# Attention score tiles over two block distances and four keys, with one exponential per distance

**Profile.** One profiled execution on the slowest core, in us unless ns is written; L12 is line 12 of the kernel. 1 busy time (PEld: TensorE's weight loads), 2 busy tenths in 40 slices (PEclk: granted clock), 3 DMA queues, 4 the chain that ended last, 5 costly groups with the idle time before them and its releaser, 6 DMA issues.

```text
span 2573.7 us, 32155 instructions; the slowest of 8 cores (2564.2 to 2573.7 us)
## 1 busy us (share of the span) xinstructions
PE 2432.7 (95%) x13172; PEld 1187.6 (46%) x13172; DVE 750.7 (29%) x1117; ACT 368.9 (14%) x466; POOL 81.9 (3%) x159
## 2 busy tenths in 40 slices
PE   3898888898699999999999999999999999999999
PEld 2445556545534444444444444444444444444444
DVE  3633433335531240142125013311511240142013
ACT  4524445303300000000000000000000000000000
POOL 0000000000000000000000000000000000000000
PEclk9999999999899999999999999999999999999999
DMA  9401111451264334434433543444344434434415
GB/s 224 149 9 34 26 34 27 100 134 38 40 112 82 72 68 82 77 67 78 82 66 68 96 77 63 82 82 70 77 75 77 73 71 82 71 73 78 79 40 155
DMA packets 35423, 198.96 MB, mean 77 GB/s; under 512 B 4754, under 2 KB 5010, under 8 KB 17042
## 3 DMA queue, kind: packets, MB, share of 16 engines
q0 software_dynamic: 21440, 160.44, 34.5%
q1 hardware_dynamic: 13842, 36.48, 4.4%
HBM read 348.95 MB, written 8.39 MB: 139 GB/s over the span
## 4 chain that ended last, share of the span: by engine, by line
PE 88%; DVE 5%; DMA 3%; issue 3%; ACT 1%; DVEq 0%; SPq 0%; ACTq 0%
PE PS L707 47%; PE PS L725 23%; PE PS L498 4%; PE PS L607 3%; DMA AR<-x_perm 3%; PE PS L475 2%; PE PS L463 2%; PE PS L536 2%; PE PS L524 2%; PE PS L683 1%; DVE AR L811 1%; DVE AR L803 1%; DVE AR L1004 1%; PE PS L621 1%; PE PS L452 0%
## 5 line engine op out<-in xcount | busy, mean ns | idle before, releaser
L707 PE MATMUL PS<-AR 128*128 128x512 bf16 x5632 | 1219.4, 379 | 0.8 <-DVE AR L1004 0.8
L707 PEld LDWEIGHTS PS<-AR 128*128 128x128 bf16 x5632 | 550.7, 98 | 666.6 <-issue 4.7
L725 PE MATMUL PS<-AR 128*128 128x512 bf16 x2816 | 620.1, 379 | 3.5 <-DVE AR L1017 3.5
L1017 DVE TENSOR_TENSOR AR<-PS,AR 128x1024 bf16<-128x1024 f32 x88 | 107.8, 1225 | 1106.4 <-ACT AR L1152 1106.4
L725 PEld LDWEIGHTS PS<-AR 128*128 128x128 bf16 x2816 | 271.0, 98 | 337.8 <-issue 19.9
L1152 ACT ACTIVATE AR<-PS 128x1024 bf16<-128x1024 f32 x88 | 90.0, 1023 | 1671.7 <-PE PS L707 1671.7
L1029 DVE SCALAR_TENSOR_TENSOR AR<-PS,AR 128x512 f32<-128x512 f32 x256 | 191.7, 749 | 310.9 <-PE PS L725 310.9
L1087 ACT ACTIVATE AR<-PS,AR 128x896 bf16<-128x896 f32 (+7 forms) x196 | 149.3, 784 | 167.4 <-PE PS L524 160.2
L1004 DVE TENSOR_TENSOR AR<-PS,AR 128x1024 bf16<-128x1024 f32 x128 | 150.2, 1215 | 6.4 <-PE PS L683 6.4
L498 PE MATMUL PS<-AR 128*128 128x512 bf16 x512 | 133.5, 386 | 15.2 <-DVE AR L839 7.6
L607 PE MATMUL PS<-AR 128*128 128x512 bf16 x512 | 117.0, 391 | 3.3 <-DVE AR L867 2.2
(11 more groups left out here) (91 smaller groups left out, 735.5 us busy)
## 6 DMA issues: line engine op xcount, KB each, us to landing
AR<-wgu POOLq DMA_DIRECT2D x88, 1024.0 KB, 8.1
AR<-wdn POOLq DMA_DIRECT2D x32, 1408.0 KB, 9.9
AR<-x_perm SPq DMA_DIRECT2D x16, 1024.0 KB, 11.8
AR<-Wq POOLq DMA_DIRECT2D x16, 512.0 KB, 6.1
AR<-Wo POOLq DMA_DIRECT2D x4, 2048.0 KB, 17.0
AR<-x_perm SPq DMA_DIRECT2D x32, 256.0 KB, 3.4
out<-AR SPq DMA_DIRECT2D x32, 256.0 KB, 2.5
AR<-Wv POOLq DMA_DIRECT2D x2, 1024.0 KB, 20.2
```

What stands on the lines that cost most here:

```text
L707: ins = nc.tensor.matmul(ps[:, tc * 512:(tc + 1) * 512], GU[n % 3][:, w, hh, :], XG[:, hh * 1024 + tc * 512: hh * 1024 + tc * 512 + 512], ...
L725: ins = nc.tensor.matmul(BANK[4 + k % 4], APR[:, it * 1024 + tt * 128: it * 1024 + tt * 128 + 128], DN[m % 2][:, it, :], start=(it == 0), ...
L1017: ve.tensor_tensor(out=APR[:, cols], in0=psU, in1=APR[:, cols], op=ALU.mult).then_inc(apr_done, 1)
```

**Starting point.**

| what | before |
| --- | --- |
| time, median of 3 runs | 2573.64 us |
| profiled execution: time, span of the slowest core | 2575.37 us, 2573.7 us |
| TensorE busy, whole span | 2432.7 us (95%) |
| attention, 198 to 494 us: TensorE busy | 253.81 us of 296, granted clock 0.99 |
| attention: VectorE busy, ScalarE busy | 116.64 us, 149.31 us |
| exponentials of the score tiles | 196, 149.3 us |
| score matmuls of 128 columns | 965 |
| weighted-value matmuls of 129 columns | 965 |

**Reference program.**

```python
q, k = apply_rope(q), apply_rope(k)
scores = einsum('bhqd,bhkd->bhqk', q, k) / sqrt(128)
slopes = 2.0 ** (-8.0 * arange(1, 17) / 16)
scores = scores + slopes[:, None, None] * min(pos_k - pos_q, 0)
scores = where(pos_k > pos_q, -inf, scores)
out = einsum('bhqk,bhkd->bhqd', softmax(scores), v)
```

**Change tried.** A tile now covers two neighbouring distances d and d + 1 and up to four key blocks, so that one matmul multiplies a key block with the 256 query columns of both distances (128 where the second falls off the end, and where only one distance of a key set is left a tile holds all its keys). Each distance of a tile has its own exponential, over blocks that lie 256 columns apart, and the weighted values wait for each distance by itself. An output bank is opened by the first block that falls into it (`AV_FIRST`), with its wait there. By the program there are 156 tiles instead of 196, 546 score matmuls instead of 965, and 306 exponentials instead of 196; the weighted-value matmuls stay 965.

```diff
@@ -36,13 +36,25 @@
 
 def _key_tiles(h):
 
+
+
+    n_own = sum(1 for d in range(8) if _SLOPES[h] * max(256 * d - 127, 0) < 150.0)
+    n_oth = sum(1 for d in range(8) if _SLOPES[h] * (256 * d + 1) < 150.0)
     out = []
-    for d in range(8):
-        if _SLOPES[h] * max(256 * d - 127, 0) < 150.0:
-            out.append((0, d))
-        if _SLOPES[h] * (256 * d + 1) < 150.0:
-            out.append((8, d))
+    for d in range(0, 8, 2):
+        for kb, n in ((0, n_own), (8, n_oth)):
+            if n - d >= 2:
+                for m0 in range(0, 8 - d, 4):
+                    out.append((kb, d, 2, m0, min(m0 + 4, 8 - d)))
+            elif n - d == 1:
+                out.append((kb, d, 1, 0, 8 - d))
     return out
+
+
+def _keys_at(tile, dd):
+
+    kb, d, nd, m0, m1 = tile
+    return range(m0, min(m1, 8 - d - dd))
 
 
 def _f32(a):
@@ -121,7 +133,15 @@
 for _tiles in HEAD_TILES:
     T0.append(T0[-1] + len(_tiles))
 NT = T0[-1]
-TILES = [(i, kb, d) for i in range(NH) for kb, d in HEAD_TILES[i]]
+TILES = [(i, tile) for i in range(NH) for tile in HEAD_TILES[i]]
+EXPS = [0]
+for _i, _tile in TILES:
+    EXPS.append(EXPS[-1] + sum(1 for dd in range(_tile[2]) if len(_keys_at(_tile, dd))))
+AV_FIRST = {}
+for _t, (_i, _tile) in enumerate(TILES):
+    for _dd in range(_tile[2]):
+        for _m in _keys_at(_tile, _dd):
+            AV_FIRST.setdefault((_i, (_m + _tile[1] + _dd) // 3), (_t, _dd, _m))
 NQT = 4
 
 
@@ -507,37 +527,47 @@
                                  start=True, stop=True).then_inc(q_rot, 1)
 
         def scores(t):
-            i, kb, d = TILES[t]
+            i, (kb, d, nd, m0, m1) = TILES[t]
             kv = HEADS[i] // 4
+            masked = kb == 0 and d == 0
             if t == T0[i]:
                 te.wait_ge(q_done, 2 * (i + 1))
             if t >= 2:
-                te.wait_ge(p_exp, t - 1)
+                te.wait_ge(p_exp, EXPS[t - 1])
             sc = PS[t % 2]
-            if kb == 0 and d == 0:
-                for b in range(2):
-                    for j in range(4 * b, 4 * b + 4):
-                        nc.tensor.matmul(sc[:, j * 128:(j + 1) * 128], IDNB, TRI,
-                                         start=(j % 4 == 0), stop=False, skip_group_check=True)
-            for j in range(d, 8):
-                key = kv * 2048 + (kb + j - d) * 128
-                ins = nc.tensor.matmul(sc[:, (j - d) * 128:(j - d + 1) * 128], KT[:, key:key + 128],
-                                       QT[i % NQT][:, j * 128:(j + 1) * 128],
-                                       start=not (kb == 0 and d == 0), stop=True, skip_group_check=True)
+            if masked:
+                for m in range(m0, m1):
+                    at = (m - m0) * nd * 128
+                    nc.tensor.matmul(sc[:, at:at + 128], IDNB, TRI,
+                                     start=(at % 512 == 0), stop=False, skip_group_check=True)
+            for m in range(m0, m1):
+                at = (m - m0) * nd * 128
+                key = kv * 2048 + (kb + m) * 128
+                j = m + d
+                n = min(nd, 8 - j) * 128
+                ins = nc.tensor.matmul(sc[:, at:at + n], KT[:, key:key + 128],
+                                       QT[i % NQT][:, j * 128:j * 128 + n],
+                                       start=not masked, stop=True, skip_group_check=True)
             ins.then_inc(sc_done, 1)
 
         def weighted_values(t):
-            i, kb, d = TILES[t]
+            i, tile = TILES[t]
+            kb, d, nd, m0, m1 = tile
             kv = HEADS[i] // 4
-            te.wait_ge(p_exp, t + 1)
-            for j in range(d, 8):
-                if t == T0[i] and j % 3 == 0 and i >= 1:
-                    te.wait_ge(o_norm, 3 * (i - 1) + j // 3 + 1)
-                ins = nc.tensor.matmul(BANK[4 + j // 3][:, (j % 3) * 129:(j % 3) * 129 + 129],
-                                       PSB[t % 4][:, (j - d) * 128:(j - d + 1) * 128],
-                                       VA[:, kb + j - d, kv, 0:129],
-                                       start=(t == T0[i] and j % 3 == 0), stop=(t == T0[i + 1] - 1),
-                                       skip_group_check=True)
+            done = EXPS[t]
+            for dd in range(nd):
+                if len(_keys_at(tile, dd)):
+                    done += 1
+                    te.wait_ge(p_exp, done)
+                for m in _keys_at(tile, dd):
+                    j = m + d + dd
+                    first = (t, dd, m) == AV_FIRST[i, j // 3]
+                    if first and i >= 1:
+                        te.wait_ge(o_norm, 3 * (i - 1) + j // 3 + 1)
+                    at = ((m - m0) * nd + dd) * 128
+                    ins = nc.tensor.matmul(BANK[4 + j // 3][:, (j % 3) * 129:(j % 3) * 129 + 129],
+                                           PSB[t % 4][:, at:at + 128], VA[:, kb + m, kv, 0:129],
+                                           start=first, stop=(t == T0[i + 1] - 1), skip_group_check=True)
             ins.then_inc(av_done, 1)
 
         def turn_output(i):
@@ -1078,14 +1108,18 @@
 
         se.wait_ge(const_ld, NCONST)
         for t in range(NT):
-            i, kb, d = TILES[t]
-            col = HEADS[i] * 16 + kb + d
-            ncols = (8 - d) * 128
+            i, tile = TILES[t]
+            kb, d, nd, m0, m1 = tile
             se.wait_ge(sc_done, t + 1)
             if t >= 4:
                 se.wait_ge(av_done, t - 3)
-            se.activation(PSB[t % 4][:, 0:ncols], PS[t % 2][:, 0:ncols], AF.Exp,
-                          bias=ALIBI[:, col:col + 1], scale=C_SCALE).then_inc(p_exp, 1)
+            for dd in range(nd):
+                n = len(_keys_at(tile, dd))
+                col = HEADS[i] * 16 + kb + d + dd
+                src = PS[t % 2].rearrange("p (m e q) -> p m e q", e=nd, q=128)[:, 0:n, dd, :]
+                dst = PSB[t % 4].rearrange("p (m e q) -> p m e q", e=nd, q=128)[:, 0:n, dd, :]
+                if n:
+                    se.activation(dst, src, AF.Exp, bias=ALIBI[:, col:col + 1], scale=C_SCALE).then_inc(p_exp, 1)
 
         def rst(k, tt):
             return RST[:, 16 + 8 * k + tt:16 + 8 * k + tt + 1]
```

**Effect.** Run time stayed within half a per cent, up by 0.31%.

The changed kernel takes 2581.58 us against 2573.54 us (medians of eight executions each), a ratio of 1.0031 (95% interval 1.0018 to 1.0044): 8 us slower, just outside the forecast range of 2565 to 2580. On the chip of the three experiments further down, the granted clock of single pairs of cores fell in many executions, mostly in stages behind the change, so those runs are compared by the attention stretch of each core, which lies ahead of these stages.

What follows compares the result with a forecast made beforehand. The prediction took TensorE to bound the attention stretch; savings of 1.2 and 4 us against costs of 2 us (ScalarE slack) and 2 us (VectorE copies) made net -1 us: 2572 us, 2565 to 2580 in 8 of 10 cases.

Steps and rivals of the forecast that it cites:

- the wait at the head change: Weighted values waiting at a head change for VectorE's normalisation, which frees the output banks; the prediction had no term for it.
- where two parts meet in one step: Query projection in the attention stretch: with 1.1 parts a tile, TensorE waits out a VectorE copy, 2 us lost.
- The gain at the same place: First tile of a head: needs two of three output banks at once, saving 0.25 us 15 times, 4 us.
- The named way to slower: Attention stretch: doubled parts and ScalarE's queue lengthen TensorE's waits by a third, giving 2582 us; chance of slower 0.22.
- ScalarE, off the path: Exponentials in the attention stretch, 196 to 306: 29 us more for ScalarE, off the path, shorter slack costing about 2 us.
- The matmuls, a small term: Scores in the attention stretch: 419 merged matmuls save about 3 ns each, 1.2 us.

**Why the prediction was wrong.**

**The cause.** The change slowed the kernel by 8 us (2573.5 to 2581.6), and 5.9 of them lie in the attention stretch (296.5 to 302.3), because it renumbered the tiles by which the query projection is paced. With 156 tiles instead of 196 the rotation of a half head, a single matmul, fell between the old head's last and the next head's first weighted values at 7 of 15 head changes. VectorE then still had the copy and the cosine product of that half head ahead of the normalisation which frees the output banks, and TensorE had no four projection matmuls to work on meanwhile. TensorE's wait for the normalisation rose from 1.0 to 9.9 us. With the parts due one tile later and the tiles and exponentials of the change kept, the wait was 1.8 us and the stretch 289.3; with the old tiles kept and the parts due three tiles earlier, the wait was 11.3 us and the stretch 313.3. So the phase alone makes the loss of the stretch and takes it away.

**The step that failed: the wait at the head change, put at nothing.** The prediction saw that the pace changes (0.9 to 1.1 parts a tile) and priced one effect of it: where two parts meet in one step, TensorE waits out a VectorE copy, 2 us in all. That term came out about right. By the program two parts meet in nine steps, in two of them part 3 and its rotation, and there the rotation waits 1.08 us each time, as here:

```profile
252.67 1.03 PE L518 MATMUL PS<-AR 128*128 128x512 bf16 x4
254.78 0.38 PE L526 MATMUL PS<-AR 128*128 128x512 bf16 x1 [1.08 <-DVE AR L833]
```

What the new pace did elsewhere was left out: it also decides which part stands at the head change, and the wait of the weighted values for the normalisation there grew by 8.9 us (1.0 to 9.9). The sum had no term for this wait.

**The gain at the same place was too large.** For the first tile of a head it counted 4 us gained, since that tile now needs only two output banks at once. At the head changes shown the eight matmuls went from 1.07 to 0.98 us, 0.09 instead of the estimated 0.25, and fifteen times 0.09 is 1.4 us. The 8.9 us in front of them outweigh it.

**The named way to slower met the time by another road.** It gave 2582 us, from the waits before the rotation and the turning growing by a third from 22.7 us. They became 13.7 + 8.8 = 22.5 us: more before the rotation, less before the turning, so the match of the time is luck. By the program a head is turned in the step of a rotation 9 times instead of 14; with the parts one tile later it is 13 times, and the wait before the turning is back at 12.6 us. The rotation's wait goes by how much TensorE has to do between part 3 and the rotation while VectorE copies. In the changed kernel 12 of the 30 rotations had there only a weighted-value tile of at most three blocks and score matmuls without a mask; they waited 0.47 to 0.53 us, 6.1 us together, and the two in one step with part 3 had nothing there. With the parts one tile later it was 3 and none, and the waits fell from 13.7 to 6.4 us. Both are again the phase.

**ScalarE, off the path as forecast.** The 110 added exponentials were put at 29 us of its time and 2 us of the kernel's. They took 16.1 us (149.2 to 165.3), because the end of one overlaps the start of one that follows at once: two of 512 columns took 1.26 us together where one has a mean of 0.68.

```profile
473.54 1.26 ACT L1122 ACTIVATE AR<-PS,AR 128x512 bf16<-128x512 f32 x2 [0.31 <-PE PS L548]
```

TensorE's wait for it before the scores went down, 1.7 to 1.3 us, and with one exponential per tile, 22 us less work for ScalarE, the stretch moved by 1 us (302.3 to 301.1). The Trainium skill's page "Perfetto Trace Analysis" (section "Optimizing Scalar/DVE Operations") says that the data-access overhead in the profiled latency of such an instruction is about twice what keeps the engine busy, since the write-acknowledgement half overlaps with the next instruction. That two in a row take less than twice 0.68 us agrees in kind.

**The matmuls, a small term as forecast.** 419 score matmuls fewer at the same columns were to save 1.2 us; TensorE's busy time fell by 1.4 (253.3 to 251.9). This does not measure the 3 ns a matmul: with one exponential per tile, on the chip of the experiments, the same matmuls took 250.2 us, 1.7 less than in the changed kernel and so more than the whole saving. The Trainium skill's page "TensorE: Matmul & The Clock Gate" (section "Wait — 56ns, not 53.3ns?") states a fixed cost of about 2.5 ns for each matmul at the higher clock; in the trace before, eight matmuls of 128 columns in 0.61 us, one of them 0.22, are (0.61 - 0.22) / 7 = 56 ns apart, which agrees.

**What stays open.** The attention stretch explains 5.9 of the 8 us. In the profiles the output projection took 1.6 us longer as well (medians 107.7 and 109.3), but the cores of the kernel before range from 105.4 to 109.8 us there, and the run with one exponential per tile, which has the change's parts, took 106.1 to 110.0 on the cores not slowed there; so this is not put down to the change. From the router to the experts the medians differ by 0.8 us (102.6 and 103.4), with cores of the kernel before from 100.9 to 103.6. No run separates VectorE's order from TensorE's missing cover in the 1.24 us of a bad head change; at one head change of the kernel before, where only the cover was missing, the wait was 0.71 us.

**What to carry to other kernels.**

Where a second stream of work is paced by counting the steps of a first one, a new step count moves the phase of the two. Where a deadline ties the second stream to each unit of the first (here each head's first tile), units of equal length repeat the same meeting, good or bad: the heads of 12 tiles had the bad one at five head changes in a row. Before such a change, list which piece falls into the few steps where engines hand buffers over, from the program, old and new; an average rate does not show it. When the result disappoints, move the phase alone before judging the new tiles: here one number was worth 13 us of the stretch, twice the stretch's loss.

**What the runs showed that was not expected.**

- A copy and a product of 0.69 us each, queued ahead of the normalisation on VectorE, which is busy 39% of the stretch (116.8 of 302.2 us), stood behind a wait of TensorE of 1.24 us at a time, together with the missing cover on TensorE: the order of VectorE's work mattered where its load did not.
- The wider tiles were not bad in themselves. With the phase moved they took 289.3 us of the stretch, 7 less than the old tiles at theirs; 250.5 us of it TensorE was busy. Whether another phase would shorten the old tiles' stretch as well was not tried.
